# Three head groups per value bank, more value pieces in other slots, and score matmuls on 64-row halves of the array

**Profile.** The page is one execution under the profiler, slowest core; times in us unless marked ns, Lnnn a source line. Parts: engine busy times, 40 slices in busy tenths (PEclk is TensorE's granted clock), DMA queues, the critical chain, the costliest instruction groups (busy, mean ns, idle before and its releaser), DMA issues.

```text
span 392.4 us, 8276 instructions
## 1 busy us (share of the span) xinstructions
PE 358.0 (91%) x2864; PEld 190.8 (49%) x2898; DVE 330.9 (84%) x859; ACT 280.0 (71%) x544; POOL 240.3 (61%) x317
## 2 busy tenths in 40 slices
PE   7889998999999999999999989999999999979753
PEld 2256453464456545554455545654456446534322
DVE  4899999789889898889988988889988998884675
ACT  2677786778768887688758886688767776867421
POOL 6385673275875688376866688467854375544431
PEclk9999999999999999999999999999999999998995
DMA  7355920842065032823075033823065000110100
GB/s 249 106 145 189 167 82 18 187 98 70 14 180 124 3 109 74 182 48 108 4 190 112 1 109 109 164 33 109 1 166 109 28 3 3 29 31 28 28 0 27
DMA packets 27158, 33.69 MB, mean 86 GB/s; under 512 B 3121, under 2 KB 24273, under 8 KB 25745
## 3 DMA queue, kind: packets, MB, share of 16 engines
q1 hardware_dynamic: 26108, 32.25, 32.0%
q10 hardware_dynamic: 1008, 0.92, 0.7%
HBM read 17.96 MB, written 14.68 MB: 83 GB/s over the span
## 4 chain that ended last, share of the span: by engine, by line
PE 53%; DVE 16%; POOL 12%; ACT 8%; issue 5%; DMA 5%; SPq 1%; POOLq 0%; ACTq 0%; DVEq 0%
PE val_ps L642 12%; PE max_ps L601 10%; PE exp_ps L622 9%; DVE rowmax L1106 6%; PE misc L555 5%; PE misc L569 5%; PE max_ps L604 5%; PE misc L562 3%; ACT prob L920 3%; DMA ks<-k_parts 2%; POOL prob L1475 2%; POOL part L520 2%; POOL xq L527 2%; POOL rot_a L510 2%; POOL rot_b L505 2%
## 5 line engine op out<-in xcount | busy, mean ns | idle before, releaser
L1106 DVE TENSOR_REDUCE rowmax<-max_ps 128x1 f32<-128x384 f32 (+2 forms) x448 | 213.5, 528 | 23.1 <-PE max_ps L604 20.5
L920 ACT ACTIVATE prob<-exp_ps 128x512 f32<-128x512 f32 x320 | 185.8, 595 | 64.5 <-PE exp_ps L622 61.7
L1475 POOL TENSOR_SCALAR_AFFINE_SELECT prob<-prob 128x512 f32<-128x512 f32 (+1 forms) x160 | 87.5, 549 | 117.2 <-ACT prob L920 116.5
L622 PE MATMUL exp_ps<-qs,ks 128*128 128x512 bf16 (+2 forms) x509 | 120.8, 301 | 7.1 <-ACT prob L920 5.1
L601 PE MATMUL max_ps<-ks,qs 128*128 128x384 bf16 (+3 forms) x483 | 111.6, 297 | 2.8 <-DVE rowmax L1106 1.5
L642 PE MATMUL val_ps<-prob,val 128*32 128x512 f32 (+1 forms) x992 | 86.7, 445 | 0.5 <-issue 0.5
L604 PE MATMUL max_ps<-causal_bf,ident_bf 128*128 128x256 bf16 (+1 forms) x320 | 80.3, 251 | 3.3 <-POOL prob L1475 1.2
L601 PEld LDWEIGHTS max_ps<-ks,qs 128*128 128x128 bf16 x512 | 44.7, 97 | 78.3 <-issue 41.1
L622 PEld LDWEIGHTS exp_ps<-qs,ks 128*128 128x128 bf16 x512 | 46.5, 98 | 37.4 <-ACT prob L920 19.9
L604 PEld LDWEIGHTS max_ps<-causal_bf,ident_bf 128*128 128x128 bf16 x320 | 31.3, 98 | 11.4
L642 PEld LDWEIGHTS val_ps<-prob,val 128*32 128x32 f32 x992 | 21.6, 109 | 23.1 <-issue 21.0
(11 more groups left out here) (160 smaller groups left out, 386.7 us busy)
## 6 DMA issues: line engine op xcount, KB each, us to landing
qs<-q_parts SPq DMA_DIRECT2D x14, 384.0 KB
ks<-k_parts SPq DMA_DIRECT2D x14, 384.0 KB, 6.4
q_parts<-part SPq DMA_DIRECT2D x8, 384.0 KB, 2.6
k_parts<-part SPq DMA_DIRECT2D x8, 384.0 KB, 2.6
q_parts<-part SPq DMA_DIRECT2D x8, 256.0 KB, 2.9
k_parts<-part SPq DMA_DIRECT2D x8, 256.0 KB, 2.9
x_res<-x SPq DMA_DIRECT2D x8, 256.0 KB, 3.5
xT<-xT SPq DMA_DIRECT2D x7, 256.0 KB, 3.3
```

The costliest lines, as they stand in the source:

```text
L622: last = nc.tensor.matmul(exp_ps[k % 2][:, at:at + T - j * P], ks[par][:, s, p, j * P:(j + 1) * P], qs[par][:, p, j * P:T], start=True, st ...
L920: nc.scalar.activation(prob[g % 2][:, k, :], exp_ps[k % 2][:, :], ACT.Exp, scale=EXP_SCALE).then_inc(exp_done, 1)
L1106: return V.tensor_reduce(to, scores, X, ALU.max)
L1475: G.affine_select(out=at, in_=at, compare_op=ALU.is_ge, fill=0.0, base=0, pattern=pattern, channel_multiplier=-1).then_inc(masked, 1)
```

**Old kernel.**

| what | number |
|---|---|
| time, median of 3 runs (lowest to highest) | 393.55 us (393.16 to 394.17) |
| the profiled execution: its time, its span | 394.14 us, 392.4 us |
| mean granted TensorE clock | 0.981 |
| TensorE matmul busy | 358.0 us (91%) |
| VectorE busy | 330.9 us (84%) |
| ScalarE busy | 280.0 us (71%) |
| GpSimd busy | 240.3 us (61%) |
| one batch takes | 44 us from 74 us to 338 us |
| first batch, 30 to 74 us: TensorE, VectorE busy | 40.70, 41.24 us of 44 |
| last batch, 338 to 370 us: TensorE, VectorE busy | 27.39, 22.79 us of 32 |
| end, 370 to 393 us: TensorE, VectorE busy | 10.77, 14.00 us of 23 |

**Task.**

```python
q, k, v = proj(wq, bq), proj(wk, bk), proj(wv, bv)          # (8, 16, 512, 8)
q, k = _apply_rope(q, cos, sin), _apply_rope(k, cos, sin)
att = jnp.einsum('bhtd,bhsd->bhts', q, k) * (1.0 / np.sqrt(8))
att = _softmax(jnp.where(causal, att, -1e10))
y = jnp.einsum('bhts,bhsd->bhtd', att, v)
x = _layernorm(x + y @ wp.T + bp)
xq, xs = _mx_quantize(x); wq, ws = _mx_quantize(weight)
x = _layernorm(x + (xq * xs) @ (wq * ws).T + bias)
```

**Change tried.** Score matmuls read 64 rows, the half of the head, in place of 128; the keys are no longer stored twice. In a slot the score unit is now k ^ 1, so that it lies on the half that the softmax bank of the slot does not use; its mask is made of two matmuls of 64 rows (rows 0 to 63 of the diagonal block, then rows 64 to 127 on the right half of its columns). The values of groups 0 to 2 are accumulated in one bank, each group's nine columns (eight channels and the denominator) in its own place of the 32, which is done by shifting the window of stationary columns; group 3 has the bank alone. So values are copied out, transposed and divided twice in a batch, not four times. The value pieces are cut finer, six in a group in place of four, and most of the chain's work stands in other slots.

```diff
-        ks = [sb(f"ks{i}", [P, 2, NP, T], BF16) for i in range(2)]
-        val = [sb(f"val{i}", [P, NT, H, VW]) for i in range(2)]
+        ks = [sb(f"ks{i}", [P, NP, T], BF16) for i in range(2)]
+        zero_rows = sb("zero_rows", [2 * NP, T], BF16)
+        val = [sb(f"val{i}", [P, NT, PAD + H * VW]) for i in range(2)]
...
-        VALUES_AT = {0: [0], 2: [1], 6: [3, 2]}
+        A, B1, C1, D1, E1 = [(0, 0, 2)], [(0, 2, 4)], [(1, 1, 3)], [(1, 3, 4), (3, 3, 4)], [(2, 2, 4)]
+        VALUES_AT = ({0: A, 1: B1, 4: C1, 5: D1, 6: E1}, {5: A, 6: B1, 7: C1, 8: D1, 9: E1},
+                     {0: A, 1: B1, 4: C1, 5: D1, 6: E1}, {0: A, 1: B1, 2: C1, 3: D1, 4: E1})
...
+        def value_columns(par, j, g, c):
+            first = PAD - CELL * (g % (NG - 1)) + VW * (4 * g + c)
+            return val[par][:, j, first:first + VW]
+        def unit_at(k):
+            return k ^ 1
+        def half(s):
+            return slice(64 * s, 64 * s + KR)
...
-                    nc.tensor.matmul(bank[:, at:at + width], qs[par][:, p, i * P:width],
-                                     ks[par][:, s, p, 0:width], start=at == 0, stop=False,
+                    nc.tensor.matmul(bank[:, at:at + width], qs[par][half(s), p, i * P:width],
+                                     ks[par][half(s), p, 0:width], start=at == 0, stop=False,
                                      skip_group_check=True)
-                nc.tensor.matmul(diagonal, ident_bf[:, :], mask, start=False, stop=True,
-                                 skip_group_check=True).then_inc(max_full, 1)
+                rows, w = half(side), len(parts) if u >= 4 else 1
+                nc.tensor.matmul(diagonal, sides_bf[rows, 0, :], causal_bf[rows, 0, 0:w, :], start=False, stop=False,
+                                 skip_group_check=True)
+                nc.tensor.matmul(diagonal[:, :, 64:P], sides_bf[rows, 1, :], causal_bf[rows, 1, 0:w, 64:P],
+                                 start=False, stop=True, skip_group_check=True).then_inc(max_full, 1)
...
-                    parts = [(2 * (k - 8), 2, 0), (2 * (k - 8) + 1, 2, 2 * P)]
+                    parts = [(k - 8, 2, 0), (k - 6, 2, 2 * P)]
...
-                                            ks[par][:, s, p, j * P:(j + 1) * P],
-                                            qs[par][:, p, j * P:T], start=True, stop=True)
+                                            ks[par][half(s), p, j * P:(j + 1) * P],
+                                            qs[par][half(s), p, j * P:T], start=True, stop=True)
...
-                    last = nc.tensor.matmul(val_ps[32 * c:32 * c + VW, j * P:T],
-                                            val[par][:, j, 4 * g + c, :], pr, start=j == 0, stop=j == 2,
-                                            skip_group_check=True)
+                    last = nc.tensor.matmul(val_ps[32 * c:32 * c + VW, at:at + width],
+                                            value_columns(par, j, g, c), pr, start=starts,
+                                            stop=j == 2 and g in (NG - 2, NG - 1), skip_group_check=True)
...
-                        if k == 7 and not (is_at(b, 0) and g == 0):
-                            copy_y(*((b, g - 1) if g > 0 else (b - 1, NG - 1)))
+                        if (g, k) == ACT_AT["y_copy"][0]:
+                            copy_y(b, 0)
+                        if (g, k) == ACT_AT["y_copy"][1] and not is_at(b, 0):
+                            copy_y(b - 1, 1)
```

More of the change, by code:

```diff
@@ L59, in build_layer @@
     VW = 32
+    KR = 64
+    CELL = D + 1
+    PAD = 2 * CELL
     assert C == P and D == 8 and NT == 4 and NG == 4 and B % 2 == 0
@@ L110, in build_layer @@
         y_raw = sb("y_raw", [P, 2, T])
-        rden = sb("rden", [P, NT, 4])
-        y_tok = sb("y_tok", [P, NT, H, D])
+        rden = sb("rden", [P, 4 * NT, NG])
+        y_tok = sb("y_tok", [P, 4 * NT, NG, D])
         backT = sb("backT", [P, T])
@@ L265, in stacked_before @@
             return 16 * 4 * f - 16 * 2 * 2
[L270 to L278, removed]
@@ L290, in build_layer @@
-        VALUES_AT = {0: [0], 2: [1], 6: [3, 2]}
+        MISC = [((0, 2), "q"), ((0, 3), "max"), ((0, 8), "y"), ((1, 1), "y_back"), ((1, 2), "max"), ((1, 3), "project"),
+                ((1, 4), "k"), ((2, 3), "max"), ((2, 7), "v"), ((3, 1), "xd_last"), ((3, 3), "max"),
+                ((3, 4), "linear_last"), ((3, 5), "xd"), ((3, 6), "y"), ((3, 8), "linear")]
+        ACT_AT = {"xd_last": (3, 2), "half_ulp_last": (2, 2),
+                  "weights": (3, 8), "q_swap": [(0, 2), (0, 3)], "k_swap": [(1, 5), (1, 6)], "y_copy": [(3, 5), (0, 7)],
+                  "y_back": (1, 1), "q_hi": (0, 8), "q_mid": (1, 2), "k_hi": (2, 3), "k_mid": (3, 4),
+                  "xd": (3, 6), "half_ulp": (2, 5), "norm1": [(1, 9), (2, 0), (2, 1), (2, 2)],
+                  "norm2": [(0, 5), (0, 6), (0, 9), (1, 0)]}
@@ new lines, in build_layer @@
+        DVE_AT = {"quantize_last": [(2, 0), (2, 2)], "norm_last": (3, 7),
+                  "weights": [(1, 4), (2, 6), (3, 2)], "y_norm": [(3, 7), (0, 9)],
+                  "stats2": (0, 1), "moments2": (0, 2), "q_cos": (0, 4), "shift2": (0, 5),
+                  "add1": (1, 4), "stats1": (1, 5), "moments1": (1, 6), "k_cos": (2, 1), "shift1": (1, 8),
+                  "block_scales": (2, 3), "binades": (2, 7), "values": (2, 8), "add2": (3, 9)}
+        POOL_AT = {"bias2_last": (3, 1), "bias1_last": (3, 7), "deviation_last": (3, 6),
+                   "deviation2": (0, 3), "q_sin": (0, 4), "q_sum": (0, 6), "bias1": (0, 1), "q_rest": (0, 9), "q_lo": (1, 3),
+                   "deviation1": (1, 6), "k_sin": (1, 7), "k_sum": (2, 1), "over_scales": (2, 4),
+                   "k_rest": (3, 3), "k_lo": (3, 6), "step_down": (2, 6),
+                   "round_add": (2, 8), "round_sub": (2, 8), "dequantize": (3, 0), "bias2": (3, 2)}
@@ L307, in misc_order @@
                     continue
-                if what in FRONT and not has_front(b) or last and (what in ("v", "xd") or what == "max" and g == NG - 1):
+                if what in FRONT and not has_front(b) or last and (what in ("v", "xd", "linear") or what == "max" and g == NG - 1):
                     continue
@@ L311, in misc_order @@
                     continue
-                order.append(((g, k), "weights" if what == "linear" and is_at(b, 1) else what))
+                order.append(((g, k), "weights" if what == "linear" and first else what))
             return order
@@ L429, in stack_pairs @@
                 src = dram[:, :, NP * s + lo:NP * s + hi, :].rearrange("r d p t -> (r d) p t")
-                to = qs[par][rows, lo:hi, :] if which == 0 else ks[par][rows, s, lo:hi, :]
+                to = (qs, ks)[which][par][rows, lo:hi, :]
                 sp.dma_start(to, src).then_inc(done, 16)
         def stack_ones(sp, par):
-            sp.wait_ge(cleared_stacks, 3 * (par + 1))
+            sp.wait_ge(cleared_stacks, 2 * (par + 1))
             if par == 0:
@@ L571, in token_rows, with score_unit @@
                 last.then_inc(use.full, 1)
[L573 to L577, removed]
+            def score_unit(b, g, k, par):
+                n = SLOTS * NG * b + SLOTS * g + k
+                u = unit_at(k)
+                bank, ago = max_bank(g, k)
+                if k == 0 and g == 0 and is_at(b, 1):
                     pe.wait_ge(ones_in[1], 16 * 2)
                 if g < 2 and is_at(b, 0):
-                    if u in (0, 2):
-                        for by, count in zip(placed, PLACED_BEFORE[2 * g + u // 2]):
+                    if k in (0, 2):
+                        for by, count in zip(placed, PLACED_BEFORE[2 * g + k // 2]):
                             pe.wait_ge(by, count)
-                elif u == 0:
+                elif k == 0:
                     pe.wait_ge(q_stacked, stacked_before(0, b + 1))
@@ L587, in score_unit @@
                     pe.wait_ge(max_done, n - ago + 1)
+                side = u % 2
                 if u < 4:
                     parts = [(u, 3, 0)]
-                    diagonal, mask = bank[:, 3 * P:T], causal_bf[:, 0, :]
+                    diagonal = bank[:, 3 * P:T].rearrange("p (w c) -> p w c", w=1)
                 elif u < 8:
                     parts = [(u - 4, 2, 0), (u - 4, 0, 3 * P)]
-                    diagonal, mask = bank[:, 2 * P:T].rearrange("p (w c) -> p w c", w=2), causal_bf[:, :, :]
+                    diagonal = bank[:, 2 * P:T].rearrange("p (w c) -> p w c", w=2)
                 else:
-                    parts = [(2 * (u - 8), 1, 0), (2 * (u - 8) + 1, 1, 2 * P)]
+                    parts = [(side, 1, 0), (2 + side, 1, 2 * P)]
                     diagonal = bank[:, :].rearrange("p (w h c) -> p w h c", w=2, h=2)[:, :, 1, :]
-                    mask = causal_bf[:, :, :]
                 for c, i, at in parts:
@@ L622, in softmax_bank, with value_part @@
                     last = nc.tensor.matmul(exp_ps[k % 2][:, at:at + T - j * P],
```

(90 more changed lines are left out.)

100 lines of the change are left out of this document (47 added, 53 removed).

**Estimate beforehand.** TensorE was taken to bound the batches, then VectorE after the change. Six full batches saving 22 us, the first 1.5 and the last 1 gave 393.5 - 24.5 = 369 us; predicted 370 us, range 360 to 390.

**Effect.** The changed kernel takes 437.18 us (431.92 to 440.63, four runs) against 393.86 us. The profiled execution took 434.68 us, its span is 433.0 us.

The account below looks back on a forecast made before the run.

Parts of the forecast that it names:

- The halves overlap likewise: In a slot, score unit and softmax bank on opposite halves run together: 0.31 us in place of 0.50, 0.19 saved.
- The rival by which program order would hide only the last mask: In the slots, the softmax bank waits for the unit's last mask; extra costs exceed the transposes' gain: about 398 us; slower 0.14.
- TensorE falls to about 35 us: TensorE per batch, from 42.31 us busy: slots save 6.9 us, two transposes fewer 2 x 0.5, extra value pieces cost 0.8.
- Two more value pieces cost some 0.1 us each: In each group's value matmuls, two more pieces add some 0.1 us each to TensorE, 0.8 us together.
- Some 2.4 us of waits will stay: Per batch, waits between engines add 2.4 us to VectorE's 37.9 us busy: about 40.3 us, 3.7 less.
- Start and end: Outside the six full batches: the first batch gains perhaps 1.5 us, the last 1, the end nothing.

**Why the prediction failed: the batch is held by waits, not by busy time.**

The main cause of the outcome, 437.2 us in place of 393.9 (433.3 where kernels are compared): the new bank, pieces and slots make TensorE wait for other engines, and the granted clock falls with the waits. With scores put back on 128 rows, and the clock as before (0.980), the kernel still took 414.55 us, 20.6 us more than the kernel before. Of these, 6.7 us went when the value pieces were made whole again; the other 13.9 us stayed although TensorE then had less to do than before (349.6 us busy against 358.0), and it waited 14.9 us for copied values. With the 64-row halves on top TensorE stands longer at these waits (21.6 us in place of 14.5), the granted clock falls from 1.00 to 0.50 after them (mean 0.872 in place of 0.981), and the time goes up by a further 18.8 us. The halves by themselves, in the old slots, cost 2.5 us (396.5 us).

**"The halves overlap likewise": right.** That was carried over from the column tiles of the value matmuls. The softmax bank starts 0.01 us behind the score unit, and a slot with a value piece behind it falls by the 0.19 us that was forecast (0.59 to 0.40 us). The rival by which program order would hide only the last mask, at 398 us, fell in its mechanism: both masks follow the unit in the program and the bank does not wait for them.

**"TensorE falls to about 35 us" a batch: mis-sized.** With the halves alone TensorE was busy for 39.8 us of a batch of 42.7 us; before, for 41.8 us of 43.4 (the forecast took a batch for 44). That is 2.0 us less, not 6.9. By the distance between starts (162 to 205 us before, 165 to 208 us with the halves alone) the scores of a batch took 2.1 us less and the miscellaneous matmuls 1.0 us more. Two things were left out of the sum. One is that the softmax bank can start only when ScalarE has emptied it: where many slots follow one another, work of 6.77 us took 6.79 us with the halves, and ScalarE was busy for 6.44 us of it. The forecast knew ScalarE only by its mean, 34.70 of 44 us. The other is the switches between tile shapes, named only in the rival: eight miscellaneous matmuls on 128 rows took 0.90 us up to the next score before (208.97 to 209.87) and 1.09 us among 64-row scores (206.23 to 207.32), and start 0.1 us later as well. The Trainium skill has a rule for this in "TensorEngine Tiling (Array Packing)", "Tiling Modes": changing the tiling mode drains the engine. The trace is in keeping with it, with these 0.1 and 0.19 us, but no run tells a drain from another cost of the switch.

**"Two more value pieces cost some 0.1 us each": mis-sized.** A piece of 256 columns takes 0.57 us and starts 0.10 us late, while 128 columns more cost 0.22 us (stretches of 512 and 384 columns took 1.00 and 0.78 us before). So some 0.24 us of a stretch are fixed. There are two stretches more in each of four groups, 1.9 us a batch, not 0.8. Undoing the cut, with scores on 128 rows, took 17.3 us off TensorE's busy time and 6.7 us off the time.

**"Some 2.4 us of waits will stay": the step that failed.** The forecast took the busy time of VectorE, 37.9 us, and added 2.4 us in which it would stand idle. The busy time came out close to that, 37.95 us a batch in the middle of the changed kernel. But VectorE stood idle for 5.5 us of a batch already before (the forecast's own row has 38.49 us of 44), for 4.9 with the halves alone, for 8.1 with scores back on 128 rows, and for 11.7 us of 49.6 in the changed kernel. The new tables were not read for what stands ahead of what. They put the copy of the values on ScalarE behind a part of the keys, that part behind GpSimd's dequantization and bias, and TensorE, whose next matmuls read the copy, behind that: 2.45 us idle up to 169.08 and up to 218.15 us, 0.96 us in another place, 21.6 us in all. With three table entries moved and a load issued earlier these waits shrank to 8.8 us, and the same matmuls took 422.5 us, though the row maxima then came up to 3.8 us late, behind other transfers.

**The clock was not reckoned with.** Before, it was 1.00 from the start to 338 us, with TensorE hardly ever idle. Matmuls that only filled the two waits for the copied values, and computed nothing that is used, brought it back to 1.00 from 162 to 338 us and took 11.4 us off the seven batches between the marks (slot (0, 3) of the first and of the last) and 6.6 us off the time. That is the price of the clock there. With it paid, the batches took 313.1 us, no less than with the halves undone (312.3): in these slots the shorter score matmuls only make the waits longer. Whether matmuls on 64 rows have a share of their own in the fall is open. With scores on 128 rows the waits at the same two places were 1.33 and 0.96 us and the clock stayed at 1.00; with the halves it fell after waits of 0.93 and 0.96 us, and in the first batch of the kernel with the halves alone after three waits of 0.22 to 0.49 us.

**Start and end.** The sum gave the first batch 1.5 us, the last 1 us and the end nothing. They lost 13 us: 7.7 us up to the mark in the first batch, of which the halves alone make 4.9 (with them the clock falls at 31 us for 10.3 us), and 5.6 us after the mark in the last.

What stays open: how the 13.9 us of the new slots that are not the cut into pieces divide between the two waits for the copied values and the rest, what share the 64 rows have in the fall of the clock, and whether a table without these waits would let the halves pay.

**What to carry to other kernels.**

Where TensorE is busy for 96% of a stretch and VectorE for 87%, a matmul made shorter is worth little until the order of the queues is checked: 6.9 us reckoned off a batch gave 0.8 us in the old slots and next to nothing in the new. A mean hides what bounds a stretch: ScalarE, at 79% over the batch, was busy for 95% of the stretch in which the halves saved nothing. A table that moves work of one engine ahead of a copy is read as a chain, engine by engine, before its busy times are summed. And the kernel before, which hardly let TensorE stand still, had the full clock as part of its time: the change opened a gap of 2.5 us in each batch, and paid for the gap and again for the slow matmuls after it.

**What was not expected of the hardware.**

Matmuls of two 64-row halves that write two PSUM banks started 0.01 us apart, past two masks that stood between them in the program. The clock, once at 0.50, stayed there for 10.3 us (233.5 to 243.8 us) in which TensorE was busy for 9.88 us, 96%, mostly with 64-row scores and miscellaneous matmuls and no value piece; the kernel with the halves alone was at 1.00 for 264 us, busy for 247.28, 94%. What brings the clock back was not tried.
